# A planned order with later load landings, three low parts on GpSimd, and 63 warm-up matmuls, in a four-layer graph network on 8 cores

**Profiler page.** One profiled execution on the slowest core, in us unless ns is written; L12 is line 12 of the kernel. 1 busy time (PEld: TensorE's weight loads), 2 busy tenths in 40 slices (PEclk: granted clock), 3 DMA queues, 4 the chain that ended last, 5 costly groups with the idle time before them and its releaser, 6 DMA issues.

```text
span 262.1 us, 5567 instructions; the slowest of 8 cores (256.8 to 262.1 us)
## 1 busy us (share of the span) xinstructions
PE 244.5 (93%) x1914; PEld 211.7 (81%) x1914; DVE 221.2 (84%) x677; ACT 158.3 (60%) x326; POOL 99.0 (38%) x137
## 2 busy tenths in 40 slices
PE   6599899999999999999999999989999999999960
PEld 5488788988987998899888988878988898977740
DVE  2249889999959989989999798998989998989754
ACT  2227476846577565764794794477656676655641
POOL 4201332631473610364612406450356337362441
PEclk9959799999999999999999999999999999999996
DMA  5995633110300100010004000101000010101011
GB/s 108 248 328 180 180 88 116 58 46 2 102 3 0 34 8 0 4 40 4 0 0 124 2 0 2 40 0 41 4 2 0 0 40 4 40 2 43 13 68 40
DMA packets 9886, 13.21 MB, mean 50 GB/s; under 512 B 769, under 2 KB 7938, under 8 KB 9602
## 3 DMA queue, kind: packets, MB, share of 16 engines
q1 hardware_dynamic: 9858, 12.86, 16.4%
HBM read 10.76 MB, written 2.10 MB: 49 GB/s over the span
## 4 chain that ended last, share of the span: by engine, by line
PE 55%; DVE 14%; issue 12%; POOL 7%; DMA 6%; ACT 3%; SPq 1%; POOLq 0%; DVEq 0%; ACTq 0%
PE psum L1691 34%; DMA adjT<-in_adj_t 3%; DMA xt_in<-in_xt 3%; PE psum L1703 3%; PE psum L1895 2%; DVE att L1090 2%; PE psum L2029 2%; PE psum L1782 2%; PE psum L1743 2%; PE psum L1868 2%; PE psum L1758 2%; PE psum L1844 2%; PE psum L1750 2%; POOL rstd L597 2%; POOL wts L679 1%
## 5 line engine op out<-in xcount | busy, mean ns | idle before, releaser
L597 POOL TENSOR_TENSOR rstd<-var_eps,minus_half 128x2 f32<-128x2 f32 x31 | 21.9, 708 | 57.3 <-DVE var_eps L1098 57.1
L1691 PE MATMUL psum<-wk_hi,xT_hi 128*128 128x258 f32 (+1 forms) x64 | 23.0, 359 | 0.0
L1691 PE MATMUL psum<-wk_hi,xT_lo 128*128 128x258 f32 (+1 forms) x64 | 21.7, 339 | 0.0
L1691 PE MATMUL psum<-wk_lo,xT_hi 128*128 128x258 f32 (+1 forms) x64 | 21.7, 338 | 0.0
L752 ACT ACTIVATE x<-res,shift,rstd 128x256 f32<-128x256 f32 x32 | 17.4, 595 | 6.2 <-DVE shift L1104 6.0
L1090 DVE TENSOR_TENSOR att<-psum,adjT 128x512 f32<-128x512 f32 x32 | 20.6, 677 | 0.5 <-PE psum L1758 0.5
L646 POOL TENSOR_TENSOR xT_lo<-xt_in,xT_hi 128x512 fp32r<-128x512 f32 x8 | 10.5, 1320 | 27.5 <-ACT xT_hi L747 27.5
L1691 PE MATMUL psum<-w_hi,zT_hi 128*128 128x256 f32 x64 | 18.4, 288 | 0.0
L1691 PE MATMUL psum<-w_hi,zT_lo 128*128 128x256 f32 x64 | 17.9, 279 | 0.0
L1691 PE MATMUL psum<-w_lo,zT_hi 128*128 128x256 f32 x64 | 17.9, 279 | 0.0
L1977 PE MATMUL psum<-ones_r 128*128 128x512 f32 x44 | 14.4, 450 | 2.0 <-DVE ones_r L1509 2.0
(11 more groups left out here) (212 smaller groups left out, 858.0 us busy)
## 6 DMA issues: line engine op xcount, KB each, us to landing
xt_in<-in_xt SPq DMA_DIRECT2D x8, 256.0 KB, 4.3
x<-in_x SPq DMA_DIRECT2D x8, 256.0 KB, 2.9
out<-wts SPq DMA_DIRECT2D x7, 256.0 KB, 2.1
vec<-in_v SPq DMA_DIRECT2D x3, 384.0 KB, 5.5
wts<-in_w SPq DMA_DIRECT2D x1, 1028.0 KB, 9.4
wts<-in_w SPq DMA_DIRECT2D x1, 1027.5 KB, 9.7
adjT<-in_adj_t SPq DMA_DIRECT2D x8, 128.0 KB, 4.4
adjN<-in_adj SPq DMA_DIRECT2D x8, 128.0 KB, 3.6
```

Of the source, the lines that this page charges most:

```text
L597: pool.tensor_tensor(rstd[k][:, :], var_eps[k][:, :], minus_half[:, :], ALU.pow) \
L1691: last = pe.matmul(dst, a, r, start=b == 0 and j == 0, stop=b == len(lhs) - 1 and j == 2)
```

**Starting point.**

| what | value |
|---|---|
| time, median of 3 runs | 264.14 us (262.46 to 264.83) |
| profiled execution: own time | 263.98 us |
| profiled execution: span of its slowest core | 262.1 us |
| spans of the eight cores | 256.8 to 262.1 us |
| mean granted TensorE clock of the cores | 0.972 (the slowest core) to 0.992 |
| busy, TensorE matmuls | 244.5 us (93%) |
| busy, VectorE | 221.2 us (84%) |
| busy, ScalarE | 158.3 us (60%) |
| busy, GpSimd | 99.0 us (38%) |
| warm-up matmuls | 44, 14.4 us busy |

**Computes.**

```python
# layer 0: 8 heads, attention by tanh
Xp = einsum('bnd,hdk->bhnk', X, Wp) + bp
Xc = einsum('bhnk,hjk->bhnj', Xp, C)
attn = tanh(A * einsum('bhnj,bhmj->bhnm', Xc, Xp))
out0 = relu(einsum('bhnm,bhmk->bhnk', attn, Xp))
# layer 1: two hypergraph convolutions (256 -> 512 -> 256), with relu and layer norm between
H = (adj != 0)
conv(x, W, b) = Dinv * (H @ (Binv * (H.T @ (x @ W.T)))) + b
out1 = conv(layer_norm(relu(conv(x, W1, b1)), gamma, beta), W2, b2) + x
# layer 2: transition from exp(leaky_relu(si + sj + ab)), three hops
Xw = X @ Wv + bv;  sj = Xw @ aw[:d];  si = Xw @ aw[d:]
H = sum over k of (T^k X) @ Wk[k] + bk[k];  out2 = relu(H)
# layer 3: gate by degree, attention by the Gram matrix of QK
xg = x * sigmoid(deg * Wd + bd);  QK = sigmoid(xg @ Wqk.T + bqk)
S = QK @ QK.T / sqrt(D) * adj;  attn = S / (S.sum + 1e-6)
out3 = relu((attn @ xg) @ Wl.T + bl + xg @ Wr.T)
# after each layer k
x = layer_norm(x + out_k)
```

**Modification.**

`PLAN` and `BANK` are given new values throughout, from a plan in which the loads land later. The lows of W1, W2 and Wqk are subtracted on GpSimd instead of VectorE. There are 63 warm-up matmuls instead of 44. TensorE's order begins, before: 12 warm-ups, prop of pair 0, 6 warm-ups, xp of pair 0, bp, xp of pair 1, one warm-up, w2_sum, xpT of pair 0, beta_turned, prop of pair 1, xcT of pair 0, 3 warm-ups, scores of pair 0, 5 warm-ups, u, xp of pair 2. After: 26 warm-ups, prop of pair 0, bp, xp of pair 0, 5 warm-ups, xpT of pair 0, prop of pair 1, 4 warm-ups, xcT of pair 0, w2_sum, scores of pair 0, xp of pair 1, beta_turned, xp of pair 2, 4 warm-ups, u, 3 warm-ups. Up to the scores of pair 1 there are 31 warm-ups before and 49 after; the other 13 and 14 stand at the end.

```diff
@@ -82,244 +82,245 @@
...
-    "adj_loaded": [72, 168, 349, 1194, 1242, 2437, 2566, 2907],
-    "xt_loaded": [120, 493, 695, 1050, 2136, 2523, 4218, 5968],
-    "once_w_1": [541],
-    "prop": [549, 1640, 2477, 3391, 4129, 4723, 5368, 6344],
-    "adjN_loaded": [589, 637, 2480, 2778, 4175, 6011, 13050, 13093],
-    "xp": [899, 1063, 2212, 2662, 3221, 3812, 4945, 8664],
-    "once_bp": [1041],
-    "once_w_2": [1098],
-    "once_w_3": [1146],
-    "once_w2_sum": [1249],
-    "once_w1_lo": [1331],
-    "xpT_turned": [1423, 2618, 3954, 5678, 8533, 10645, 13374, 14918],
-    "once_beta_turned": [1467],
-    "once_w2_lo": [1810],
-    "once_u": [2128],
-    "x0_loaded": [2179, 2735, 4132, 5925, 8057, 10550, 12964, 15394],
-    "once_wqk_lo": [2576],
-    "once_v_1": [2864],
-    "hid_0": [3436, 5087, 6935, 8807, 12202, 14066, 16572, 19073],
-    "once_end_store_1": [25116],
...
+    "adj_loaded": [72, 168, 349, 1785, 2239, 2788, 4321, 4364],
+    "xt_loaded": [120, 541, 733, 1613, 2110, 2745, 3335, 3671],
+    "adjN_loaded": [445, 637, 2153, 2196, 3258, 4407, 13768, 13854],
+    "once_w_1": [589],
+    "prop": [954, 1336, 2747, 3678, 4233, 4870, 5514, 6675],
+    "once_bp": [999],
+    "xp": [1021, 1888, 2204, 2999, 3365, 3959, 5091, 8767],
+    "xpT_turned": [1292, 2703, 4101, 5832, 8909, 10776, 13053, 15553],
+    "once_w2_sum": [1580],
+    "once_w1_lo": [1599],
+    "once_w_2": [1656],
+    "once_w_3": [1699],
+    "x0_loaded": [1742, 2973, 4278, 5948, 8176, 10953, 13811, 15162],
+    "once_v_1": [1828],
+    "once_beta_turned": [2031],
+    "once_u": [2363],
+    "once_w2_lo": [2731],
+    "once_wqk_lo": [3322],
+    "hid_0": [3538, 5234, 7082, 8953, 12209, 14300, 16788, 19256],
+    "once_end_store_1": [25315],
...
     "warm_up": [
-        6, 50, 94, 138, 182, 226, 270, 314, 358, 402, 446, 490, 600, 644, 688, 732, 776, 820, 1211, 1769,
-        1793, 1816, 1997, 2021, 2044, 2067, 2090, 2529, 2906, 2929, 2952, 22395, 22419, 22442, 22542, 22668,
-        22691, 22714, 22738, 22761, 23639, 23662, 23686, 24384],
+        6, 50, 94, 138, 182, 226, 270, 314, 358, 402, 446, 490, 534, 578, 600, 622, 644, 666, 688, 710, 754,
+        798, 842, 886, 908, 930, 1169, 1192, 1216, 1239, 1262, 1388, 1411, 1434, 1457, 2346, 2359, 2360, 2361,
+        2364, 2368, 2390, 2591, 2615, 2638, 2661, 2842, 2865, 2888, 22350, 22373, 22396, 22420, 22639, 22662,
+        22685, 22708, 22887, 22910, 22934, 22957, 23841, 23864],
 }
 
 
...
-    "att_0": [0, 2, 2, 4, 7, 2, 0, 6],
-    "hid_0": [6, 2, 3, 4, 7, 6, 3, 1],
-    "prop": [7, 6, 0, 5, 2, 2, 4, 2],
-    "u": [0],
-    "xT2": [3, 5, 0, 0, 0, 0, 0, 4],
-    "xp": [6, 4, 1, 3, 7, 0, 6, 3],
...
+    "att_0": [2, 0, 7, 4, 4, 0, 0, 6],
+    "hid_0": [0, 7, 2, 5, 4, 0, 4, 2],
+    "prop": [7, 5, 1, 1, 2, 7, 1, 2],
+    "u": [4],
+    "xT2": [4, 4, 5, 4, 2, 0, 2, 1],
+    "xp": [5, 1, 7, 4, 5, 3, 6, 7],
...
     "warm_up": [
-        0, 0, 0, 0, 0, 0, 0, 0, 0, 0, 0, 0, 0, 0, 0, 0, 0, 0, 0, 0, 0, 0, 7, 7, 7, 7, 7, 7, 7, 7, 7, 0, 0, 0,
-        0, 0, 0, 0, 0, 0, 0, 0, 0, 0],
+        0, 0, 0, 0, 0, 0, 0, 0, 0, 0, 0, 0, 0, 0, 0, 0, 0, 0, 0, 0, 0, 0, 0, 0, 0, 0, 0, 0, 0, 0, 0, 0, 0, 0,
+        0, 0, 3, 3, 3, 3, 0, 0, 0, 0, 0, 0, 0, 0, 0, 4, 4, 4, 4, 4, 4, 4, 4, 4, 4, 4, 4, 4, 4],
 }
 
 
@@ -716,6 +717,25 @@
                 rstd_of(1, n, p)
 
 
+            def sub_lo(dst, src, hi_part, name):
+                pool.tensor_tensor(dst, src, hi_part, ALU.subtract).then_inc(sem(name), 1)
+
+
+            def once_w1_lo_step(n, p):
+                pool.wait_ge(sem("w1_hi"), 1)
+                sub_lo(w1_lo[:, :, :], w1_f[:, :, :], value(w1_hi[:, :, :]), "w1_lo")
+
+
+            def once_w2_lo_step(n, p):
+                pool.wait_ge(sem("w2_hi"), 1)
+                sub_lo(w2_lo[:, :, :], w2_f[:, :, :], value(w2_hi[:, :, :]), "w2_lo")
+
+
+            def once_wqk_lo_step(n, p):
+                pool.wait_ge(sem("wqk_hi"), 1)
+                sub_lo(wqk_lo[:, :, :], wqk_f[:, :, :], value(wqk_hi[:, :, :]), "wqk_lo")
+
+
             def end_rstd_of(g):
                 n, p = PAIRS, PAIRS - 1
                 pool.wait_ge(sem("mv3"), 2 * p + 2 * g + 2)
...
@@ -734,6 +754,7 @@
 
             steps = dict(
                 once_end_rstd_0=once_end_rstd_0_step, once_end_rstd_1=once_end_rstd_1_step,
+                once_w1_lo=once_w1_lo_step, once_w2_lo=once_w2_lo_step, once_wqk_lo=once_wqk_lo_step,
                 y0_bias=y0_bias_step, qk=qk_step, edge_0=edge_0_step, rstd_2=rstd_2_step,
                 once_ident0=once_ident0_step, once_bk=once_bk_step, s_lo=s_lo_step, xT0_lo=xT0_lo_step, x1_rest=x1_rest_step,
                 once_wk12_lo=once_wk12_lo_step, hid_pow_0=hid_pow_0_step, r_bias=r_bias_step, si_diag=si_diag_step,
@@ -1185,11 +1206,6 @@
                                          op0=ALU.max, op1=ALU.add).then_inc(sem("res2"), 1)
 
 
-            def once_w2_lo_step(n, p):
-                dve.wait_ge(sem("w2_hi"), 1)
-                lo(w2_lo[:, :, :], w2_f[:, :, :], value(w2_hi[:, :, :]), "w2_lo")
-
-
             def edge_w_step(n, p):
                 if p == 0:
                     dve.wait_ge(sem("consts"), 3)
@@ -1563,11 +1579,6 @@
                 mask(3, n, p)
 
 
-            def once_w1_lo_step(n, p):
-                dve.wait_ge(sem("w1_hi"), 1)
-                lo(w1_lo[:, :, :], w1_f[:, :, :], value(w1_hi[:, :, :]), "w1_lo")
-
-
             def pxT_lo_step(n, p):
                 wait(dve, "pxT_hi", n)
                 wait(dve, "hid_1", p)
@@ -1586,11 +1597,6 @@
                 dve.scalar_tensor_tensor(out=wlr_lo[:, :, :], in0=wlr_f[:, :, :], scalar=0.5,
                                          in1=value(wlr_hi[:, :, :]),
                                          op0=ALU.mult, op1=ALU.subtract).then_inc(sem("wlr_lo"), 1)
-
-
-            def once_wqk_lo_step(n, p):
-                dve.wait_ge(sem("wqk_hi"), 1)
-                lo(wqk_lo[:, :, :], wqk_f[:, :, :], value(wqk_hi[:, :, :]), "wqk_lo")
 
 
             def end_of(g):
@@ -1649,7 +1655,7 @@
                 hop2_read=hop2_read_step, var_0=var_0_step, var_1=var_1_step, var_2=var_2_step,
                 var_3=var_3_step, shift_0=shift_0_step, shift_1=shift_1_step, shift_2=shift_2_step,
                 shift_3=shift_3_step, once_beta_w2=once_beta_w2_step, deg_inv_1=deg_inv_1_step, res2=res2_step,
-                once_w2_lo=once_w2_lo_step, edge_w=edge_w_step, layer_stats_2=layer_stats_2_step,
+                 edge_w=edge_w_step, layer_stats_2=layer_stats_2_step,
                 edge_n=edge_n_step, aggregate_2=aggregate_2_step, res1=res1_step, node_r=node_r_step,
                 scores=scores_step, hid_read_0=hid_read_0_step, xT2_lo=xT2_lo_step, hid_read_1=hid_read_1_step,
                 once_wp_lo=once_wp_lo_step, hid_stats=hid_stats_step, hid_mv=hid_mv_step, gate_arg=gate_arg_step, deg=deg_step,
@@ -1663,8 +1669,7 @@
                 aggregate_1=aggregate_1_step, alpha=alpha_step, mask_0=mask_0_step, mask_1=mask_1_step,
                 once_wk0_lo=once_wk0_lo_step, once_ones_r=once_ones_r_step, mask_2=mask_2_step, xg_lo=xg_lo_step,
                 rows_0=rows_0_step, hop1_read_0=hop1_read_0_step, deg_inv_0=deg_inv_0_step, mask_3=mask_3_step,
-                once_w1_lo=once_w1_lo_step, pxT_lo=pxT_lo_step, inc=inc_step, once_wlr_lo=once_wlr_lo_step,
-                once_wqk_lo=once_wqk_lo_step)
+                 pxT_lo=pxT_lo_step, inc=inc_step, once_wlr_lo=once_wlr_lo_step)
             for step, p in timetable(steps):
                 steps[step](p + 1, p)
```

More of the change, by code:

```diff
@@ L84 @@
 PLAN = {
-    "adj_loaded": [72, 168, 349, 1194, 1242, 2437, 2566, 2907],
+    "adj_loaded": [72, 168, 349, 1785, 2239, 2788, 4321, 4364],
     "once_ident0": [90],
-    "xt_loaded": [120, 493, 695, 1050, 2136, 2523, 4218, 5968],
+    "xt_loaded": [120, 541, 733, 1613, 2110, 2745, 3335, 3671],
     "once_ones_r": [184],
-    "inc": [350, 620, 1711, 2636, 3482, 4247, 4827, 5718],
-    "edge_n": [382, 704, 2291, 2955, 3577, 4283, 4913, 5754],
+    "inc": [350, 1025, 1478, 3077, 3770, 4569, 5009, 5599],
@@ L91 @@
+    "edge_n": [381, 1057, 1621, 3131, 3801, 4601, 5148, 5937],
     "once_w_0": [397],
[L92 to L98, removed]
-    "once_w_1": [541],
-    "prop": [549, 1640, 2477, 3391, 4129, 4723, 5368, 6344],
@@ L101 @@
-    "xT0_lo": [559, 913, 1957, 2122, 2802, 3361, 4666, 6954],
-    "adjN_loaded": [589, 637, 2480, 2778, 4175, 6011, 13050, 13093],
-    "once_wp_hi": [741],
-    "once_v_3": [743],
-    "once_wp_lo": [814],
-    "xp": [899, 1063, 2212, 2662, 3221, 3812, 4945, 8664],
-    "once_bp": [1041],
-    "once_bp_read": [1082],
-    "once_w_2": [1098],
-    "xp_read": [1123, 2510, 3864, 5599, 7793, 10304, 13288, 14830],
-    "once_w_3": [1146],
-    "once_c_lo": [1183],
-    "once_gamma_h": [1205],
-    "once_w1_hi": [1223],
@@ L115 @@
-    "once_w2_sum": [1249],
-    "deg": [1278, 1661, 2923, 3450, 11093, 12372, 18738, 20467],
-    "once_w1_lo": [1331],
-    "xpT_turned": [1423, 2618, 3954, 5678, 8533, 10645, 13374, 14918],
```

(190 more changed lines are left out.)

**Forecast.** TensorE was taken as full in the middle, leaving start-up idle time and clock falls as removable; 264.1 - 4.0 + 1.3 - 0.8 = 260.6 us, predicted as 260.4 us, range 256.8 to 265.0.

**After the run.** Change in run time: +1.3%.

The changed kernel took 267.19 us (median of 4 runs, 266.53 to 267.34), against 264.49 us before (median of 4 runs, 262.46 to 265.14). The ratio is 1.0131, with a 95% interval of 1.0073 to 1.019: slower by 2.7 us.

The account below looks back on a forecast made before the run.

Parts of the forecast that it names:

- VectorE gains 0.8 us: From 20 to 27 us VectorE is busy 6.72 of 7 us; the lows of W1 and W2 leaving it save 0.8 us.
- the clock gives back 4.0 us: In the start-up, added warm-ups mostly remove the first clock fall and part of the second: 4.0 of 5.1 us.
- eight warm-ups and the step for bp close the gap of 2.97 us: Before the first product of X·Wp, eight more warm-ups fill some 2.2 of 2.97 us idle, bp most of the rest.
- ten warm-ups inside the work cost 1.3 us: Up to 40 us, some ten more warm-ups cost 2.7 us, of which 1.3 us is real, since some fill waits.
- order elsewhere 0.0: Orders and banks in the rest of the kernel change nothing, 0.0 us, with 2 us of spread either way.
- The bad case: Clock falls anyway at another gap, added warm-ups cost 2.7 us, middle waits add 1 to 2 us: 267.5 us.

**Why the prediction was wrong.**

The prediction was 260.4 us, from 4.0 us given back by the clock, 1.3 us lost to warm-ups and 0.8 us won on VectorE (from 264.1 us these give 260.6 us; 0.2 us more was allowed for the slowest core). Measured were 267.19 us against 264.49 us, slower by 1.31% (0.73% to 1.9%). The time is that of the slowest of eight cores. The median span over all cores, called a typical core below, went from 258.7 to 263.4 us, 4.8 us more.

**The main cause.** Of the three lows that the change gives GpSimd, those of W1 and W2 are 128 x 1024 subtractions out of SBUF, and while GpSimd runs one, VectorE's operations with two SBUF inputs stand still until it ends. In the slowest core the low of W2 ran on GpSimd from 31.89 us for 2.39 us, and VectorE's subtraction for the layer-2 weights, begun at 31.94 us, took 2.89 us instead of 0.68 us. VectorE's reading of pair 1's product stands behind it, and TensorE waited for that reading, up to 2.1 us. With the low of W2 alone moved some 10 us later the subtraction took 0.68 us again and a typical core fell from 263.4 to 260.6 us; with TensorE's start-up order changed back in part (nine warm-ups out, x turned of pair 1 early, its product again right behind that of pair 0), the same move took it from 262.6 to 260.1 us. So 2.5 us or more of the 4.8 us hang on one meeting of two engines. The time did not show it by itself: with that move alone it was 267.87 us, since the slowest core then stood 4.4 us above the mean at a mean clock of 0.970 to 0.978. With the move and the start-up edits together it was 262.51 us, a ratio of 1.0049 to the kernel before, and the slowest core stood 1.1 us above the mean.

The Trainium skill states this, in "SBUF — State Buffer", section "Who interferes with whom": a VectorE instruction with two SBUF inputs contends with a GpSimd instruction that reads SBUF, and the later one is blocked for the whole of the earlier one. The trace agrees: 31.89 + 2.39 us is GpSimd's end, and 34.28 + 0.68 us is within 0.15 us of the end of VectorE's 2.89 us.

**The step that failed most: "VectorE gains 0.8 us".** The prediction took the 1.22 us of each of the two largest lows off VectorE's load and gave GpSimd's side no price. VectorE lost 3.1 us of operations, and its busy time rose, from 221.2 to 226.7 us in the slowest core. With the three lows put back on VectorE its busy time was the same (226.8 us against 226.7 us, medians of eight cores), though it did 3.1 us of work more: by these totals, what the move saved came back as blocked time. A typical core gained 1.1 us by putting them back, so under the new plan the move cost it 1.1 us. The other 3.6 us came with the plan itself, its order and its warm-ups. GpSimd's operations meet VectorE's in it even so: with the lows on VectorE the same subtraction still took 1.79 us in four of eight cores, beside another GpSimd operation. That all the growth of VectorE's busy time under the new plan (220.4 to 226.8 us with the same operations) is blocked time is argued and not measured one by one. "GPSIMD Engine Reference" of the Trainium skill, section "3.1 Elementwise — side-by-side cycle accounting", has GpSimd about two times slower on such an operation; here it was 2.39 us against 1.22 us, so such a low can block VectorE for twice the time that it saves.

**The step "the clock gives back 4.0 us".** In the slowest core it came near: 5.1 us of lost clock before, 1.7 us after, 3.4 us given back. But the prediction read the gap of one core as the kernel's. Cores 0, 4, 5 and 7 of the profiled execution before kept the full clock up to 60 us, and such a core has no clock to win back; it only sees the new order. The slowest core stood 1.9 us above the mean after the change, against 1.6 to 2.8 us in three sets of runs of the kernel before, so no gain of the clock shows in the time beyond that spread. Eight more warm-ups alone, put into the kernel before, left a typical core as it was (258.6 us) and the time within its spread (ratio 0.9979, 0.9927 to 1.0032).

**The step "eight warm-ups and the step for bp close the gap of 2.97 us".** They did not, in the slowest core. Eight more took 1.8 us (26 took 7.89 us, the 18 before 4.43 and 1.62 us) and not 2.2 us. In the changed order VectorE scales the incidence for prop of pair 0 only behind the low of Wp, so prop came behind the landing of Wp's load. TensorE was idle for 1.39 us there, then did prop and bp, and the first product of X and Wp began at 12.59 us instead of 11.27 us, at half clock (0.50 in 12.6 to 15.3 us).

**The step "ten warm-ups inside the work cost 1.3 us".** No such cost shows. With nine of them left out a typical core stayed at 263.4 us: they filled waits. One such wait stands where the product of pair 1, 1.5 us of work, had stood before it moved behind the scores of pair 0. Without the nine the clock fell more often (11 of 24 cores with a mean under 0.98 instead of 6 of 32). With that product put back as well a typical core took 262.6 us, 0.8 us less, in one execution.

**The step "order elsewhere 0.0".** Nearly right for the middle: a core that kept the full clock in the start-up was 4.5 us late at the first product with W1, at 40.70 us, and 4.7 us late at the end. The prediction allowed the new order 2 us of spread, and looked for its cost in the middle; nearly all of the loss was in the first 41 us.

**The bad case came near by luck.** The prediction's other side, 267.5 us, is close to what was measured, but by other steps: the clock falls as before, the warm-ups cost 2.7 us, and the middle loses 1 to 2 us. But the clock gave 3.4 us back in the slowest core, nine of the warm-ups cost a typical core nothing, and the part behind the first 41 us lost 0.2 to 0.6 us.

**The theory that fell.** The late loads looked like the cause: the load of W2's group went out at 20.35 us instead of 13.03 us in the slowest core, and TensorE waited 1.14 us for it. With the load issued at some 13 us that wait was gone and a typical core took 263.5 us, unchanged, as TensorE then waited 1.9 us for VectorE.

**What stays open.** With the low of W2 moved, nine warm-ups out and the product of pair 1 back, a typical core took 260.1 us, some 1.4 to 1.9 us more than before. In the profiled executions 0.5 us of that stood at the first product with W1 and some 0.6 us came behind it (medians of eight cores). Moving the low of Wqk too brought the first product with W1 0.9 us forward (37.69 us instead of 38.55 us, in two cores whose first product began at 11.3 us), but the part behind it took 1.4 us longer. So the rest is VectorE's order ahead of pair 1's masks, other blocked operations, or the later first product; no run tells these apart. Why the clock fell in more cores when only the low of W2 was moved is open as well.

**What to carry to other kernels.**

Before a step is moved to GpSimd to relieve VectorE, look at what VectorE does in the same microseconds: an operation with two SBUF inputs can stand still until GpSimd's ends (2.89 us instead of 0.68 us here), and what counts is which engine waits for it. A table of planned times that does not know this can put the two side by side. And a kernel's time on eight cores is a typical core plus the bad luck of the slowest: read a core without a fall of the clock for what the order costs, and the slowest one for what the clock costs.

**What the runs showed of the hardware.**

- The block hits small operations as hard as large ones: with the product of pair 1 put back, a 128 x 4 subtraction of VectorE took 2.31 us beside GpSimd's 128 x 1024 one, against 0.15 us in the changed kernel.
- It hits operations with one SBUF input too: `inc`, a comparison of 128 x 256 against a constant, took 1.40 us in core 4 after the change, beside GpSimd's low of x turned at 15.68 us, against 0.29 us in the kernel before. Reductions (0.42 us) and operations that read one operand from PSUM (the masks, 0.68 us) kept their times.
- Warm-ups over a wait can be free of cost and help to hold the clock: leaving out nine left the median span of a core at 263.4 us, and 11 of 24 cores then had a mean clock under 0.98 instead of 6 of 32.
- The start-up order counts for the clock too: with the nine out but the product of pair 1 back and the low of W2 later, none of 72 cores was under 0.98.
